# Edge blocks of 128 edges in 49 groups in place of 125 edges in 50 groups, in a four-layer graph kernel

## What was changed

The edges lie on 128 partitions of 196 columns: 127 partitions are full, and the last one holds the rest, 108 edges and then dummies. There are 49 groups. Each edge input is loaded by two transfers, one for the full partitions and one for the last; the attribute load has two as well, and once the last partition has no more edges it is split into halves of 64 and 63 partitions. The loops of the kernel take an odd number of groups.

```diff
@@ -38,11 +38,11 @@
 H = 256
 R = 32
 NB = 8
-EP = 125
-C = E // EP
+C = -(-E // (P * 4)) * 4
+FULL = E // C
+REST = E - FULL * C
 J = 4
 G = C // J
-PAIRS = G // 2
 DUMMY = J * P
 NR = N + DUMMY
 T = 512
...
@@ -432,7 +428,7 @@
 
         def edge_rows(a, g):
 
-            return a.rearrange("(p c) f -> p c f", p=EP)[:, bass.ds(g * J, J), :]
+            return a[0:FULL * C, :].rearrange("(p c) f -> p c f", p=FULL)[:, bass.ds(g * J, J), :]
 
         def node_rows(a, start, rows=T):
 
@@ -489,7 +485,7 @@
         def same(keys):
             return {k: k for k in keys.split()}
 
-        in_first = (G // 2 + 1) // 2 * 2
+        in_first = sum(t // 2 % 2 == 0 for t in range(G))
         q0x = [phase("e0", in_first, "", {"x_in": "gathered", "x_out": "rows_saved"}),
                phase("e0", G - in_first, "", {"x_in": "more_added", "x_out": "rows_loaded"})]
         q0 = phase("e0", G, "",
@@ -508,7 +504,7 @@
         qn = phase("n", NT, "in v1 attr_mean agT h3_ps h3_pre h3 y_ps x2b t3 x3"
                    " stats scales",
                    {"agT_ps": "other_ps", "x3_out": "rows_saved", "agT_low": "sum_kept", "rr_high": "sum", "rr_low": "residual_0", "x2T_low": "turned_low", "zsum": "rows", "zpart": "turned_more", "scaled": "hot", "x2T_ps": "turned_ps", "x2T": "turned", "h1_ps": "hidden_ps", "h1": "hidden", "z_ps": "logit_ps",
-                    "attn": "attention", "x2": "normed", "attr_in": "attr_loaded"})
+                    "attn": "attention", "x2": "normed", "attr_in": "types_loaded"})
         q3 = phase("e3", G, "att_relu att_saved",
                    {"hd_in": "more_added", "dif": "residual_0", "hot_p": "hot", "hid_ps": "hidden_ps", "hid": "hidden", "att_ps": "logit_ps", "att": "attention",
                     **same("meta"), "hot": "columns_made", "used": "columns_multiplied",
@@ -542,8 +538,10 @@
             sp.wait_ge(s_pad, 6)
             for tile, a in ((src_x, src), (src_s, src), (dst_x, dst), (dst_s, dst), (et_i, edge_type),
                             (ew_s, edge_weight)):
-                sp.dma_start(tile[0:EP, :], a.rearrange("(p c) -> p c", p=EP)).then_inc(s_e, 16)
-            sp.dma_start(nrm[0:EP, :], edge_weight1.rearrange("(p c) o -> p (c o)", p=EP)).then_inc(s_e, 16)
+                sp.dma_start(tile[0:FULL, :], a[0:FULL * C].rearrange("(p c) -> p c", p=FULL)).then_inc(s_e, 16)
+                sp.dma_start(tile[FULL:FULL + 1, 0:REST], a[FULL * C:E].rearrange("(p c) -> p c", p=1)).then_inc(s_e, 16)
+            sp.dma_start(nrm[0:FULL, :], edge_weight1[0:FULL * C, :].rearrange("(p c) o -> p (c o)", p=FULL)).then_inc(s_e, 16)
+            sp.dma_start(nrm[FULL:FULL + 1, 0:REST], edge_weight1[FULL * C:E, :].rearrange("(p c) o -> p (c o)", p=1)).then_inc(s_e, 16)
 
             sp.wait_ge(s_zero, 1)
             sp.dma_start(x3[N:NR, :].rearrange("(p j) f -> p (j f)", p=P), zeros[:, 0:J * D]).then_inc(x3_pad, 16)
@@ -570,7 +568,13 @@
                 tr.again(sp, q1["src_eq"])
                 ends_of(tr, src_b, ENDS_SRC, q1["src_in"])
                 tr.again(sp, q1["attr_sum"])
-                sp.dma_start(at[0:EP, tr.s, :, 0:A], edge_rows(edge_attr, tr.t)).then_inc(q1["attr_in"][tr.s], 16)
+                rows, first = edge_rows(edge_attr, tr.t), FULL * C + tr.t * J
+                if first < E:
+                    sp.dma_start(at[0:FULL, tr.s, :, 0:A], rows).then_inc(q1["attr_in"][tr.s], 16)
+                    sp.dma_start(at[FULL:FULL + 1, tr.s, :, 0:A], edge_attr[first:first + J, :].rearrange("(p j) f -> p j f", p=1)).then_inc(q1["attr_in"][tr.s], 16)
+                else:
+                    sp.dma_start(at[0:P // 2, tr.s, :, 0:A], rows[0:P // 2]).then_inc(q1["attr_in"][tr.s], 16)
+                    sp.dma_start(at[P // 2:FULL, tr.s, :, 0:A], rows[P // 2:FULL]).then_inc(q1["attr_in"][tr.s], 16)
 
             for q in q0x:
                 q["x_out"].all(sp, 16)
@@ -592,7 +596,7 @@
                     for n in range(2 * (tr.t - ATTR_FROM), min(2 * (tr.t - ATTR_FROM + 1), FILL_TURNS + 1)):
                         fill_part(sp, agg1, row1_flat, D, n, s_fill1)
 
-            assert FILL_TURNS == G - 1
+            assert FILL_TURNS <= G and REST % J == 0
             for t in range(G):
                 edges_1(Turn(t // 2, t % 2))
 
@@ -617,17 +621,17 @@
 
             for attr_tr in attr_starts(True, 0):
                 attr_loads(attr_tr)
-            for i in range(G // 2):
-                for s in range(2):
-                    tr = Turn(i, s)
-                    for attr_tr in attr_starts(True, tr.t + 1):
+            for t in range(G + 1):
+                if t < G:
+                    tr = Turn(t // 2, t % 2)
+                    for attr_tr in attr_starts(True, t + 1):
                         attr_loads(attr_tr)
                     tr.again(sp, q2["dst_eq"])
                     ends_of(tr, dst_b, ENDS_DST, q2["ends_in"])
                     tr.again(sp, q2["v"])
-                    sp.dma_start(flat(fa, s), group_rows(xsrc, tr)).then_inc(q2["x_in"][s], 16)
-                    if tr.t >= 1:
-                        x1_loads(tr.t - 1)
+                    sp.dma_start(flat(fa, tr.s), group_rows(xsrc, tr)).then_inc(q2["x_in"][tr.s], 16)
+                if 1 <= t <= FB:
+                    x1_loads(t - 1)
 
 
             q1["attr_added"].all(sp, 64)
...
@@ -707,7 +711,7 @@
                                     pattern=[[-1, P]], channel_multiplier=1).then_inc(s_const, 1)
             nc.gpsimd.affine_select(out=lower[:], in_=lower[:], compare_op=ALU.is_gt, fill=0.0, base=0,
                                     pattern=[[1, P]], channel_multiplier=-1).then_inc(s_const, 1)
-            pool.wait_ge(s_e, 16 * 7)
+            pool.wait_ge(s_e, 16 * 14)
 
             def column(tile, t, j):
                 return tile[:, t * J + j:t * J + j + 1]
@@ -914,12 +918,12 @@
             nc.vector.memset(ones_b[:], 1.0).then_inc(s_pad, 1)
             nc.vector.memset(at[:], 0.0).then_inc(s_at, 1)
             dve.wait_ge(s_at, 1)
-            nc.vector.memset(at[0:EP, :, :, A:AW], 1.0).then_inc(s_at, 1)
+            nc.vector.memset(at[:, :, :, A:AW], 1.0).then_inc(s_at, 1)
             dve.wait_ge(s_const, 5)
             nc.vector.tensor_copy(part[:], part_i[:])
             nc.vector.tensor_copy(dummy[:], dummy_i[:])
             nc.vector.tensor_copy(numbers[:], numbers_i[:])
-            dve.wait_ge(s_e, 16 * 7)
+            dve.wait_ge(s_e, 16 * 14)
             for k, tile in ((SRC, src_s), (DST, dst_s), (ETYPE, et_i), (NORM, nrm), (EW, ew_s)):
                 nc.vector.tensor_copy(meta[:, :, k:k + 1], tile[:].rearrange("p (c o) -> p c o", o=1)).then_inc(s_meta, 1)
 
@@ -1416,9 +1420,9 @@
                     last = nc.scalar.activation(absd[:, k, :], dst_b[:, tr.s, :], ACT.Abs, bias=m[:, tr.s, k, DST:DST + 1], scale=-1.0)
                 last.then_inc(s_abs[tr.s], 1)
 
-            def where_equal(tr, equal_done, count=0):
-
-                act.wait_ge(s_abs[tr.s], tr.i + (count + 1))
+            def where_equal(tr, equal_done, count=(0, 0)):
+
+                act.wait_ge(s_abs[tr.s], tr.i + (count[tr.s] + 1))
                 for k in range(J):
                     last = nc.scalar.activation(big0[:, tr.s, k, :], absd[:, k, :], ACT.Relu, bias=1.0, scale=-1.0)
                 last.then_inc(equal_done[tr.s], 1)
@@ -1565,9 +1569,10 @@
             node_steps(act, node_scalar)
 
 
-            with act.Fori(0, G // 2) as i:
-                for s in range(2):
-                    tr = Turn(i, s)
+            def attention(st):
+                tr = st.tile(0)
+                s = tr.s
+                if tr:
                     tr.now(act, q3["dT_ps"])
                     tr.again(act, q3["hid_ps"])
                     nc.scalar.copy(x2T[:, s, :], bk[0][:]).then_inc(q3["dT"][s], 1)
...
@@ -1596,7 +1603,7 @@
                     distances(nxt)
                     where_equal(nxt, q4["dst_eq"], E4_BEFORE)
 
-            E4_BEFORE = G // 2
+            E4_BEFORE = ((G + 1) // 2, G // 2)
             edge_steps(act, edges_4)
 
             for b in range(FB):
@@ -1641,7 +1648,7 @@
             def attr_totals(tr, bank):
 
                 tr.now(pe, q1["src_eq"])
-                tr.now(pe, q1["attr_in"], 16)
+                tr.now(pe, q1["attr_in"], 32)
                 tr.before(pe, q1["attr_kept"])
                 for j in range(J):
                     for n in range(2):
@@ -1748,7 +1755,7 @@
             q1["sum_kept"].all(pe)
             q1["y_read"].all(pe, J)
             q1["y_read_scalar"].all(pe, J)
-            attr_starts(False, G - 2)[0].now(pe, q1["attr_kept"])
+            [attr_tr for t in range(G) for attr_tr in attr_starts(False, t)][-1].now(pe, q1["attr_kept"])
 
             def edges_2(st):
                 tr, nxt, prev = st.tile(0), st.tile(1), st.tile(-1)
```

More of the change, by code:

```diff
@@ L157, in edge_steps @@
     pipeline(eng, step, G, 1, 1)
-def pair_steps(eng, step, ahead=0):
-    pipeline(eng, step, PAIRS, ahead, 0)
```

(19 more changed lines are left out.)

## The program it belongs to

```
x0 = layernorm(x + relu(segment_sum((sum_b x[src] @ W[b] * comp[type, b]) * norm, dst) + b0))
x1 = layernorm(x0 + segment_sum(edge_weight * x0[src], dst) @ W.T + b)
agg = segment_mean(edge_attr, src)
h = relu([x1, agg] @ W1 + b1) @ W2 + b2;  h = h * sigmoid(h @ Wa + ba)
x2 = layernorm(x1 + relu([x1, h] @ W3 + b3) @ W4 + b4)
att = sigmoid(relu(relu((x2[src] - x2[dst]) @ V1 + c1) @ V2 + c2))
w = att / segment_sum(att, src)[src]
out = layernorm(x2 + segment_sum(w * x2[src], dst))
```

## Where the time went without the edit

| what | value |
|---|---|
| median of 3 runs | 5549.5 us |
| profiled execution | 5563.59 us |
| its span | 5561.8 us |
| PE busy | 4208.1 us (76%) |
| DVE busy | 4291.8 us (77%) |
| POOL busy | 3955.1 us (71%) |
| ACT busy | 3172.2 us (57%) |
| mean DMA rate | 152 GB/s |

### One profiled run, no edit

One profiled execution on the slowest core, in us unless ns is written; L12 is line 12 of the kernel. 1 busy time (PEld: TensorE's weight loads), 2 busy tenths in 40 slices (PEclk: granted clock), 3 DMA queues, 4 the chain that ended last, 5 costly groups with the idle time before them and its releaser, 6 DMA issues.

```text
span 5561.8 us, 94628 instructions
## 1 busy us (share of the span) xinstructions
PE 4208.1 (76%) x22525; PEld 3327.5 (60%) x22525; DVE 4291.8 (77%) x12012; ACT 3172.2 (57%) x6822; POOL 3955.1 (71%) x7373
## 2 busy tenths in 40 slices
PE   4599996555555399999999999999978888777200
PEld 3478885444444377777777777777744446666100
DVE  8877776888887589999999999999954445555577
ACT  0088884333333278888888888888841114444466
POOL 6646777788777777777777777777777774555544
PEclk6599997666666699999999999999989999999655
DMA  8898975888887622222222222222212223444588
GB/s 289 305 348 242 260 150 130 234 239 236 234 244 218 160 79 92 92 92 90 87 92 92 88 89 92 92 90 87 92 59 78 77 78 92 93 96 91 168 306 289
DMA packets 416682, 843.09 MB, mean 152 GB/s; under 512 B 106079, under 2 KB 212458, under 8 KB 372586
## 3 DMA queue, kind: packets, MB, share of 16 engines
q1 hardware_dynamic: 256842, 634.49, 33.1%
q0 software_dynamic: 140800, 101.79, 12.7%
q10 hardware_dynamic: 18848, 104.72, 4.8%
HBM read 468.58 MB, written 372.20 MB: 151 GB/s over the span
## 4 chain that ended last, share of the span: by engine, by line
PE 37%; POOL 11%; DMA 8%; issue 4%; DVE 2%; ACT 1%; SPq 0%; POOLq 0%; DVEq 0%; ACTq 0%
PE yB L1614 14%; PE yA L1614 11%; PE bk L1614 9%; POOL x L724 4%; DMA x<-fd,uniq 4%; PE bk L1625 3%; POOL fb L720 3%; DMA fb<-x,dst_x 2%; DMA row<-x 2%; POOL fa L720 2%; ACT big L1608 1%; DVE f_st L1330 1%; DVE fc L1264 0%; PE yA L1850 0%; POOL f_y L896 0%
## 5 line engine op out<-in xcount | busy, mean ns | idle before, releaser
L724 POOL DMA_INDIRECT agg<-fd,uniq x400 | 684.5, 1711 | 256.9 <-issue 194.6
L724 POOL DMA_INDIRECT x<-fd,uniq x200 | 314.0, 1570 | 278.4 <-DMA x<-fd,uniq 171.2
L1533 ACT ACTIVATE x2s<-vb,nbias,nry 128x128 f32<-128x128 f32 x784 | 323.5, 483 | 294.4 <-POOL fd L838 259.6
L1614 PE MATMUL bk<-fc,big 128*128 128x128 f32 x3200 | 391.3, 282 | 52.0 <-ACT fd L1591 46.9
L1625 PE MATMUL bk<-ident,fc 128*128 128x128 f32 x400 | 88.6, 361 | 445.8 <-DVE fc L1127 408.8
L1614 PEld LDWEIGHTS bk<-fc,big 128*128 128x128 f32 x3200 | 375.7, 196 | 72.0 <-issue 35.3
L724 POOL DMA_INDIRECT attr<-ag,uniq x200 | 330.5, 1652 | 116.1 <-issue 78.3
L1614 PEld LDWEIGHTS bk<-w4s,prod 128*128 128x128 f32 x3136 | 365.5, 192 | 63.2 <-issue 34.7
L1614 PE MATMUL bk<-w4s,prod 128*128 128x128 f32 x3136 | 397.8, 280 | 4.5 <-DVE t L1190 2.8
L838 POOL TENSOR_TENSOR fd<-x2s,b4b 128x512 f32<-128x512 f32 x196 | 343.2, 1751 | 24.9 <-issue 24.7
L1625 PEld LDWEIGHTS bk<-ident,fc 128*128 128x128 f32 x400 | 58.3, 183 | 458.0 <-DVE fc L1127 417.5
(11 more groups left out here) (290 smaller groups left out, 14350.0 us busy)
## 6 DMA issues: line engine op xcount, KB each, us to landing
agg<-row ACTq DMA_DIRECT2D x49, 1024.0 KB
agg<-row SPq DMA_DIRECT2D x49, 1024.0 KB, 6.5
fa<-x SPq DMA_DIRECT2D x196, 256.0 KB, 2.6
fc<-agg SPq DMA_DIRECT2D x196, 256.0 KB, 2.9
x<-fe SPq DMA_DIRECT2D x196, 256.0 KB, 2.3
out_dram<-big SPq DMA_DIRECT2D x49, 1024.0 KB, 4.8
rr_low<-ends SPq DMA_DIRECT2D x150, 256.0 KB, 3.9
attr<-zeros SPq DMA_DIRECT2D x49, 776.0 KB, 8.4
```

The source lines that it names most:

```text
L724: nc.gpsimd.indirect_dma_start(tab, bass.IndirectOffsetOnAxis(unique(tr.t, j, v), 0), tiles[j], None, compute_op=ALU.add).then_inc(done, 16)
L1533: last = nc.scalar.activation(x2s[:, tr.s, j, :], vb[:, tr.s, j, :], ACT.Identity, bias=nbias[:, before.s, 0, j:j + 1], scale=nry[:, befor ...
L1614: return nc.tensor.matmul(o, l, r, start=(k == 0), stop=(k == n - 1))
```

## Forecast, written ahead of the run

Each edge pass loses one of 50 turns, priced by what paces that pass. The savings 1 + 11.5 + 14 + 10.1 + 11.1 = 48 us (0.9%) gave 5501 us, range 5488 to 5519.

## On the chip

Change in run time: +1.1%.

The kernel became slower: 5614.6 us against 5552.64 us, medians of six runs each, a ratio of 1.0114 with a 95% interval of 1.0091 to 1.0137. The forecast was 5501 us. All ratios compare the means of the fast runs of two kernels (a run over 1.5% above the fastest of its kernel is not one), while a median is over all runs.

The account below looks back on a forecast made before the run.

Parts of the forecast that it names:

- layer 0: Edge pass with TensorE busy for 592 of 623 us: the turn that goes carries no attribute work and saves 11.5 us.
- what is added is small: Added work: the attribute load becomes two transfers on SyncE's queue, which waits rather than works; the odd turn count only shifts slots' counts.
- the term for the start: Start of the kernel: seven more small transfers cost some 2 us.
- The slower side: Split attribute loads land late, stalling TensorE and GpSimd 2 us for each of 49 groups: 98 us, 5600 us; chance of slower 0.02.
- the last scatter pass: Scatter-adds of layer 3, serialized by their landing: one turn fewer saves 11.1 us.
- the attention: Edge pass of gathers, difference and next gathers, 495.4 us over 49 intervals: one turn fewer saves 10.1 us.
- the first pass: Numbering of duplicates, 246 us for 50 turns; table fills stay 50, so one turn fewer saves 3 us.
- layer 1: Edge pass at 20.7 us a turn, no engine full, ending on GpSimd's scatter-adds: one turn fewer saves 14 us.

## Afterwards

### Why the prediction was wrong

The main cause of the slowdown is the load of 127 partitions. At the start it runs on one of the 16 DMA engines, at about 22 GB/s and a share of 0.07, and the next transfer in SyncE's queue is held meanwhile. With the same edges loaded in pieces of 128, 64 or 63 partitions, and no load of a single one, the kernel went from 1.0114 to 0.9993 of the time before, about 67 us. With the 127 partitions cut into 64 and 63 and the one-partition loads kept, it went to 0.9976, and the one-partition attribute load held the queue for 0.63 us instead of 16.6 us. With the one-partition attribute loads left out and 127 partitions in every attribute load, it rose to 1.0219.

The start's part is seen in every step: the queue is held six times for 4.0 to 6.4 us, and VectorE waits for the last load until 44.4 us. In layer 0 the path is open in part. The loads of destination ends leave late, but no instruction of ScalarE waited for them; its wait for the attribute adds to land grew from 7.3 to 43.3 us, and was 10.4 us with the even pieces. In the one trace with the 127 cut and the single partitions kept, layer 0 still took 654.6 us, though that kernel's median is as low as the other's.

- Failed, the step that decided the sign: "what is added is small", the attribute load becoming two transfers in a queue that has time to spare. I counted transfers and their bytes and did not ask how many partitions each has. 27 of the new pairs held the queue for a median of 16.6 us, 19 of them in layer 0. Layer 0, forecast to lose 11.5 us, gained 39.0 us. With even pieces it took 615.9, 612.0 and 615.0 us in three kernels, after 622.7 us before, so its term was a little too large as well: 6.8 to 10.7 us and not 11.5.
- Failed, the same mistake in the term for the start: I gave the seven extra loads 2 us in sum. The start grew by 27.7 us, from 25.7 to 53.4 us. With even pieces it was 25.4 us.
- The slower side was named, split attribute loads that land late and stall the engines for 98 us in all, 5600 us, and given a chance of 0.02. The time was near by luck: it came from 2 us for each of 49 groups, while 27.7 us of the loss lay in the start. The chance was far too low: no row had shown a load of such a shape, so the term was unpriced, not small.
- Failed, for the last scatter pass: one turn of 11.1 us was to go, since a turn is four issues and a landing. Its turn count fell and its turns grew, and the pass went from 546.4 to 562.9 us between first and last add. I took the landing time as given, but it depends on the sizes and pitches of tables that the adds do not write: with the three shrunken tables of saved rows and edge ends at their old sizes the same adds took 541.4 us, and with even pieces as well 532.5 us. Both together brought the kernel to 0.9939 of the time before.
- Held: the attention lost 13.7 us with the wait that follows it and 10.7 us between the first and last difference (forecast 10.1), and the first pass 1.9 us (forecast 3).
- Right in part by luck: layer 1 lost 13.5 us (forecast 14), but with 8 loads of 127 partitions in it. In three kernels with even pieces, two of them with old table sizes as well, it lost 37.4, 35.4 and 18.9 us, so one turn less was worth more there than the forecast gave it, or other transfers landed earlier; no run tells which.
- Not forecast: the node pass of 196 tiles, which the diff leaves alone apart from one semaphore's name, took 2182.5 us after 2173.8 us, and 2180.7 to 2191.1 us in all runs with 49 groups. No run explains it. It stays open, as does the scatter of the totals (nine of ten runs between 5522.05 and 5584.46 us with the 127 cut in two).

The idea of one turn fewer for each pass was sound, and worth about 0.6% (0.27% to 0.95%) once both side effects were away, of the 0.9% that was forecast.

### What to carry to other kernels

When a tile is filled up to more partitions, look first at how many partitions each of its transfers then covers: 127 partitions ran on one DMA engine and held the queue for microseconds, 64 and 63 in two transfers did not hold it. A transfer that holds an issuing queue for microseconds need not be the slow one; look at the one ahead of it. And a table in HBM whose size follows a tiling constant can change the landing times of other transfers, so a change of that constant is best tried once with the old sizes.

### What the runs showed of the hardware that was not expected

- Loads of 127 partitions with 97.2 KB passed at about 22 GB/s and a share of 0.07, where the first pass of the kernel before moved 310 GB/s at a share of 0.84. Those of 127 partitions with 384-byte pieces (190.5 KB) held the next transfer of its queue for 10.0 to 20.2 us.
- The wait shows on the following transfer of the same queue, whatever that is: a load of one partition (16.6 us with the 127 ahead, 0.63 us without it), or the load of the destination ends (10.37 us in one case, where the single partitions were left out).
- Beside such a load ScalarE's wait for scatter-adds to land grew in layer 0: 43.3, 40.8 and 40.9 us in the three kernels with it, 7.3 us before and 5.8 to 10.4 us in the three with even pieces. In the one with the 127 cut it was 28.4 us, which no run explains.
- The last scatter pass took 561.9, 551.7 and 532.5 us with the old sizes of no, two and three tables of saved rows and edge ends, though the same rows were written. What in their beginnings and pitches does it was not found.
